# Two stores and then two loads from SP, in place of one store and one load, in a Fourier layer kernel

## The chip, the cores and the metric

The kernel runs on one core of one Trainium2 chip. The metric is the device time of one execution in microseconds (us); lower is better. Before the change it is 2514.75 us, the median of 3 runs (2506.57 to 2535.55).

## What is computed

One layer of a Fourier neural operator, over 16 images of 64 channels and 256 x 256 pixels in float32. Cut to what matters:

```python
x_ft = jnp.fft.rfft2(x, axes=(-2, -1))
top = jnp.einsum('bixy,ioxy->boxy', x_ft[:, :, :MX, :MY], w1)
bot = jnp.einsum('bixy,ioxy->boxy', x_ft[:, :, H - MX:, :MY], w2)
...
x_spec = jnp.fft.irfft2(out_ft, s=(H, W), axes=(-2, -1))
x_loc = jnp.einsum('oi,bixy->boxy', conv_w, x) + conv_b[None, :, None, None]
h = jax.nn.gelu(x_spec + x_loc + x, approximate=False)
g = h.reshape(B, GROUPS, C // GROUPS, H, W)
mu = g.mean(axis=(2, 3, 4), keepdims=True)
var = g.var(axis=(2, 3, 4), keepdims=True)
g = (g - mu) / jnp.sqrt(var + EPS)
return g.reshape(B, C, H, W) * gn_w[None, :, None, None] + gn_b[None, :, None, None]
```

The normalisation needs the mean and the variance over a whole image, so no pixel of an image can be written out before the last pixel of that image has been through the gelu.

## The kernel before

**Stages.** The kernel reads the input twice. The first stage reads all 16 images and keeps only the low Fourier modes. A short middle stage multiplies these by the weights and writes the mixed modes to a scratch tensor in device memory. The last stage, which is the longest and the one the change is in, reads every image again, adds the inverse transform to the 1x1 convolution, applies the gelu, normalises and writes the result.

**Tiles and ring.** In the last stage an image is 16 tiles (`TILES`) of 128 partitions x 2048 float32 values, 1 MB each, in device memory as on chip. A tile is loaded into one of 20 places (`RING = NX + TILES`): the 4 places called `x_tiles` (0 to 3) and the 16 called `home` (4 to 19). It is computed there in place, normalised in place, and stored from there. So a place can take a new tile as soon as the store of its old tile has landed. The tile that replaces tile t of image b is the one 20 tiles later: tile t+4 of image b+1.

**Who does what on a tile.** PE waits for the load (`ring_in`), multiplies the tile by the convolution matrix (L522) and adds the inverse transform of the modes (L526). ACT applies the gelu and puts the result back into the tile's place (L618). DVE takes statistics of it (L719). After the 16th tile of an image a short chain over DVE, PE and POOL (L722 to L733, L501, L507, L769) makes a scale and a shift for each channel, and DVE then normalises the finished image's tiles (`norm`, L697), two ahead of the tile whose statistics it takes for the next image. Each `norm` raises the semaphore `normed` by one.

**What sets the order of the transfers.** SP issues all transfers of the stage, in the order in which its program is written, and it is one queue. `store(b, t)` (L368 to L374) waits for `normed` to reach the tile's number, and then issues the store (L373), which raises `stored` of its place when it has landed. `load(b, t)` (L325 to L332) waits until the store that last used the place has landed (the wait is L330), and then issues the load (L331). `next_load(b, t)` is the load of the tile that replaces tile t of image b, and does nothing past the last image. `stores_and_loads(b, more)` is SP's program for one image: first eight fetches of 64 KB of the modes of the image after next (`fetch_modes`, L360, behind a wait for `permuted` at L397), then the 16 stores, with the replacing loads one tile behind. While SP waits at any of these, nothing that stands behind in its program is issued.

Of the kernel before, what the change touches and what calls it, by code (L numbers as in the profile page):

```python
# [59 lines left out]
TILES = HH * W // TILE  # L60
# [6 lines left out]
QUAD = 4  # L67
JJ = 2
LEAD = 2
RING = NX + TILES  # L70
PHASES = 5
HC = C // JJ
# [69 lines left out]
def fno_layer(nc, x, w1_re, w1_im, w2_re, w2_im, conv_w, conv_b, gn_w, gn_b, const, out):  # L142
    ctx = ExitStack()
    with ctx:
# [6 lines left out]
        def sem(name):  # L151
            return ctx.enter_context(nc.semaphore(name))
# [60 lines left out]
        x_in = [sem(f"x_in{i}") for i in range(NX)]  # L213
        ring_in = [sem(f"ring_in{i}") for i in range(RING)]
        w_in = [sem(f"w_in{i}") for i in range(3)]
# [30 lines left out]
        sp_turn = sem("sp_turn")  # L246
        stored = [sem(f"stored{i}") for i in range(RING)]


        def at_ring(b, t):  # L250

            i, j = (0, b) if isinstance(b, int) else b
            b = PHASES * i + j
            return b, (TILES * j + t) % RING, RING // PHASES * i + (TILES * j + t) // RING

# [17 lines left out]
        def _(sp):  # L273
# [51 lines left out]
            def load(b, t):  # L325

                b, r, uses = at_ring(b, t)
                if not at_start(uses):
                    sp.wait_ge(stored[r], 16 * uses)
                    sp.sem_inc(sp_turn, 1)  # L330
                sp.dma_start(ring[r], x_b[:, bass.ds(b, 1), t * TILE:(t + 1) * TILE]  # L331
                             .rearrange("p a n -> p (a n)")).then_inc(ring_in[r], 16)  # L332
# [4 lines left out]
            for j in range(STORES):  # L337
# [3 lines left out]
                first = MX_STORE * j if j < STORES // 2 else SLOTS - MX_STORE * (j - STORES // 2 + 1)  # L341
# [10 lines left out]
            def fetch_modes(b):  # L352

                src = scratch.rearrange("(r b) k n -> r b k n", r=2)
                for first in range(2):
                    for jj in range(JJ):
                        for r in range(2):
                            part = src[(r + first) % 2, bass.ds(b, 1)].rearrange("a k n -> (a k) n")
                            at = jj * C + r * SLOTS
                            sp.dma_start(raw[at:at + SLOTS, first].rearrange("p o k -> p (o k)"),  # L360
                                         part[:, jj * HC * MY:(jj + 1) * HC * MY]).then_inc(raw_in, 16)
# [6 lines left out]
            def store(b, t):  # L368

                b, r, _ = at_ring(b, t)  # L370
                sp.wait_ge(normed, TILES * b + t + 1)
                sp.sem_inc(sp_turn, 1)
                sp.dma_start(out_b[:, bass.ds(b, 1), t * TILE:(t + 1) * TILE]  # L373
                             .rearrange("p a n -> p (a n)"), ring[r]).then_inc(stored[r], 16)  # L374
# [9 lines left out]
            def next_load(b, t):  # L384

                b = (0, b) if isinstance(b, int) else b
                t += RING
                b = (b[0], b[1] + t // TILES)
                if not isinstance(b[0], int) or PHASES * b[0] + b[1] < B:
                    load(b, t % TILES)  # L390

            def stores_and_loads(b, more):

                if more:
                    n = at_ring(b, 0)[0]
                    sp.wait_ge(permuted, 2 * (n + 2))
                    sp.sem_inc(sp_turn, 1)  # L397
                    fetch_modes(n + 2)
                for t in range(TILES):
                    store(b, t)  # L400
                    if t:
                        next_load(b, t - 1)
                next_load(b, TILES - 1)

            stores_and_loads(0, True)
            with sp.Fori(0, 2) as i:
                for j in range(1, PHASES + 1):
                    stores_and_loads((i, j), True)
            for j in range(1, PHASES + 1):
                stores_and_loads((2, j), 2 * PHASES + j < B - 2)  # L410
            for r, done in enumerate(stored):
                sp.wait_ge(done, 16 * ((B * TILES - r - 1) // RING + 1))

# [223 lines left out]
        def _(dve):  # L637
# [48 lines left out]
            def low_parts(b, sl, jj):  # L686
                n = JJ * (SL * b + sl) + jj
                for q in range(QUAD):
                    dve.wait_ge(high, QUAD * n + q + 1)
                    part = [rows[sl % 2][32 * i:32 * i + 32].rearrange("p r (j q s) -> p j q r s", q=QUAD, s=2)  # L690
                            [:, 8 * jj:8 * jj + 8, q] for i in (0, 2)]
                    src = ps_slice[32 * q:32 * q + 32, jj, :].rearrange("p (j r s) -> p j r s", j=8, s=2)
                    nc.vector.tensor_tensor(part[1], src, part[0].bitcast(F32), ALU.subtract).then_inc(low, 1)  # L693

            def norm(image, t):
                _, r, _ = at_ring(image, t)
                nc.vector.tensor_scalar(ring[r], ring[r], scale, shift, ALU.mult, ALU.subtract).then_inc(normed, 1)  # L697

            def before(image):
                return (image[0], image[1] - 1) if isinstance(image, tuple) else image - 1  # L700

            def image(image, first, last):

                b = at_ring(image, 0)[0]
                if not first:
                    for t in range(LEAD):
                        norm(before(image), t)
                for t in range(TILES):
                    nxt = t // SL_TILES + 1
                    if t % SL_TILES < JJ and not (last and nxt == SL):  # L710
                        low_parts(b + nxt // SL, nxt % SL, t % SL_TILES)
                    if not first and t + LEAD < TILES:
                        norm(before(image), t + LEAD)
                    r = at_ring(image, t)[1]
# [112 lines left out]
```

## Time and profile before

| | |
|---|---|
| median of 3 runs | 2514.75 us (2506.57 to 2535.55) |
| profiled execution, its own time | 2526.83 us |
| its span in the trace | 2525.0 us |
| mean granted TensorE clock | 0.947 of full |
| PE busy | 2080.8 us (82%) |
| DVE busy | 1707.2 us (68%) |
| ACT busy | 1029.7 us (41%) |
| POOL busy | 651.0 us (26%) |
| moved by DMA | 837.15 MB, mean 332 GB/s |
| a 1 MB load into `home`, median from issue to landing | 9.0 us |
| a 1 MB store from `home`, median from issue to landing | 10.4 us |

The busy shares are means over stages with different limits, so the table alone doesn't say what bounds the stage that the change is in. That stage runs from the first store at 1066.6 us to the end; its transfers, its waits and its rates have to be read there.

### The profile page before, as it was taken

How to read it: one execution, taken by the hardware profiler on the slowest of the kernel's cores; microseconds unless marked ns; L12 is line 12 of the kernel's file. 1: busy time of each engine (PE TensorE's matmuls, PEld its weight loads, DVE VectorE, ACT ScalarE, POOL GpSimd, SP SyncE). 2: the span in 40 equal slices, each digit the busy share in tenths (PEclk: the TensorE clock that was granted, in tenths of full speed). 3: DMA queues.
4: the chain of work that ended last, by engine and by line, in shares of the span. 5: the costliest groups of instructions: out<-in, count | busy, mean ns of one | idle time of the engine just before them, and what ended most of it. 6: DMA issues, size and time to landing. Idle time of an engine off the chain costs nothing.

```text
span 2525.0 us, 31850 instructions
## 1 busy us (share of the span) xinstructions
PE 2080.8 (82%) x10308; PEld 1115.6 (44%) x10308; DVE 1707.2 (68%) x2244; ACT 1029.7 (41%) x1253; POOL 651.0 (26%) x306
## 2 busy tenths in 40 slices
PE   6867687676877897998998888989888998888891
PEld 1222222222322894555555544555555554555551
DVE  2423324332333115799899996999898999899895
ACT  0211112111121214665565554655655655655550
POOL 0000000000000003344444443444344444344340
PEclk9989999899999997999999988999999999999996
DMA  9999999999999757199999998999999999999998
GB/s 363 338 311 362 319 348 342 318 365 318 332 368 325 120 130 291 44 391 346 342 408 352 333 348 323 358 373 356 347 362 361 376 377 341 345 366 362 349 402 346
DMA packets 254157, 837.15 MB, mean 332 GB/s; under 512 B 19281, under 2 KB 52945, under 8 KB 188241
## 3 DMA queue, kind: packets, MB, share of 16 engines
q1 hardware_dynamic: 254032, 835.61, 91.8%
q8 instruction: 64, 1.05, 0.2%
q14 instruction: 61, 0.49, 0.1%
HBM read 562.91 MB, written 272.63 MB: 331 GB/s over the span
## 4 chain that ended last, share of the span: by engine, by line
DMA 45%; PE 27%; DVE 12%; issue 7%; SPq 5%; ACT 2%; POOL 1%; DVEq 0%; ACTq 0%; POOLq 0%
DMA out<-home 20%; DMA x_tiles<-in_x 16%; DMA out<-x_tiles 6%; PE ps_main L522 6%; PE ps_slice L426 6%; DVE stats L719 5%; PE ps_main L440 5%; SPq L281 3%; DVE row_modes L693 3%; DVE home L697 3%; PE ps_extra L426 2%; DMA home<-in_x 2%; PE ps_slice L472 2%; PE ps_main L472 2%; PE ps_main L526 2%
## 5 line engine op out<-in xcount | busy, mean ns | idle before, releaser
L522 PE MATMUL ps_main<-home,mix 128*128 128x512 f32 x1632 | 883.2, 623 | 104.2 <-DMA home<-in_x 76.0
L526 PE MATMUL ps_main<-idft_w,row_modes 128*128 128x256 f32 x2048 | 844.4, 494 | 0.0
L618 ACT ACTIVATE home<-ps_main,params 128x1024 f32<-128x1024 f32 x408 | 451.5, 1114 | 446.4 <-PE ps_main L526 444.1
L526 PEld LDWEIGHTS ps_main<-idft_w,row_modes 128*128 128x128 f32 x2048 | 399.8, 195 | 518.5 <-issue 518.5
L778 POOL CAST row_modes<-row_modes 32x2048 fp32r<-32x2048 f32 x128 | 254.9, 1991 | 1280.0 <-ACT row_modes L606 1262.7
L719 DVE BATCH_NORM_STATS2 stats<-home 128x6 f32<-128x512 f32 x816 | 504.5, 678 | 43.3 <-ACT home L618 43.1
L782 POOL CAST row_modes<-row_modes 32x2048 fp32r<-32x2048 f32 x128 | 354.2, 2767 | 318.0 <-DVE row_modes L693 312.4
L646 DVE STREAM_TRANSPOSE sums<-ps_slice 128x512 f32<-128x512 f32 x128 | 133.0, 1056 | 373.2 <-PE ps_main L440 231.9
L693 DVE TENSOR_TENSOR row_modes<-ps_slice,row_modes 32x512 fp32r<-32x512 f32 x512 | 352.7, 689 | 25.9 <-ACT row_modes L606 9.6
L426 PE MATMUL ps_slice<-x_tiles,dft_h 128*64 128x512 f32 x1024 | 254.2, 625 | 136.5 <-DMA x_tiles<-in_x 134.1
L606 ACT CAST row_modes<-ps_slice 32x512 fp32r<-32x512 f32 x512 | 308.6, 603 | 95.9 <-PE ps_slice L493 86.4
L572 ACT COPY spec<-cols 32x512 f32 x64 | 68.8, 1075 | 674.3 <-DVE cols L657 673.1
L697 DVE TENSOR_SCALAR home<-home,small 128x2048 f32<-128x2048 f32 x204 | 312.4, 1541 | 3.6
L522 PEld LDWEIGHTS ps_main<-home,mix 128*128 128x128 f32 x1632 | 258.2, 195 | 126.3 <-issue 68.6
L426 PE MATMUL ps_extra<-x_tiles,dft_h 128*64 128x512 f32 x1024 | 244.5, 603 | 71.9 <-DMA x_tiles<-in_x 69.6
L522 PE MATMUL ps_main<-x_tiles,mix 128*128 128x512 f32 x416 | 225.9, 625 | 20.7 <-DMA x_tiles<-in_x 13.6
L646 DVE STREAM_TRANSPOSE sums<-ps_extra 128x512 f32<-128x512 f32 x128 | 132.7, 1053 | 156.4 <-PE ps_extra L426 156.0
L426 PEld LDWEIGHTS ps_slice<-x_tiles,dft_h 128*64 128x64 f32 x1024 | 68.9, 141 | 317.1 <-issue 270.1
L426 PEld LDWEIGHTS ps_extra<-x_tiles,dft_h 128*64 128x64 f32 x1024 | 64.8, 136 | 242.3 <-issue 199.7
L493 PE MATMUL ps_slice<-idft_h,modes 64*128 64x64 f32 x2048 | 134.8, 283 | 37.8 <-DVE row_modes L693 23.0
L618 ACT ACTIVATE x_tiles<-ps_main,params 128x1024 f32<-128x1024 f32 x104 | 115.0, 1113 | 103.9 <-PE ps_main L526 103.3
L493 PEld LDWEIGHTS ps_slice<-idft_h,modes 64*128 64x128 f32 x2048 | 126.1, 195 | 47.1 <-issue 40.7
(50 smaller groups left out, 959.8 us busy)
## 6 DMA issues: line engine op xcount, KB each, us to landing
x_tiles<-in_x SPq DMA_DIRECT2D x512, 512.0 KB, 7.5
home<-in_x SPq DMA_DIRECT2D x204, 1024.0 KB, 9.0
out<-home SPq DMA_DIRECT2D x204, 1024.0 KB, 10.4
x_tiles<-in_x SPq DMA_DIRECT2D x52, 1024.0 KB, 8.5
out<-x_tiles SPq DMA_DIRECT2D x52, 1024.0 KB, 10.9
modes<-mixed_modes SPq DMA_DIRECT2D x128, 64.0 KB, 3.6
weights<-in_L_conv_w_re SPq DMA_DIRECT2D x3, 2048.0 KB, 20.1
weights<-in_L_conv_w_im SPq DMA_DIRECT2D x3, 2048.0 KB, 20.5
```

Of the source, the lines that this page charges most:

```text
L426: mm = pe.matmul(ps_tile[t % TURNS][g * NF:(g + 1) * NF, :], dft_h[:, r, :], x_t[:, g, :, r, :], start=(r == 0), stop=(r == 1))
L493: mm = pe.matmul(ps_slice[:, jj, i * 64:(i + 1) * 64], w, idft_h[half, sl * 64:(sl + 1) * 64], start=True, stop=True)
L522: pe.matmul(bank, mix[:], ring[r][:, o:o + BANK], start=True, stop=True, skip_group_check=True)
L526: mm = pe.matmul(bank[:, a * W:(a + 1) * W], rows[sl % 2][:, row, :], idft_w[:], start=False, stop=True, skip_group_check=True)
L606: nc.scalar.copy(dst, src).then_inc(high, 1)
L618: nc.scalar.activation(ring[r][:, o:o + GRP], ps_main[:, 2 * (g % 2):2 * (g % 2) + 2, :].rearrange("p a n -> p (a n)"), ACT.Gelu, bias=par ...
L646: nc.vector.transpose(dst, src).then_inc(a_turned, 1)
L693: nc.vector.tensor_tensor(part[1], src, part[0].bitcast(F32), ALU.subtract).then_inc(low, 1)
L697: nc.vector.tensor_scalar(ring[r], ring[r], scale, shift, ALU.mult, ALU.subtract).then_inc(normed, 1)
L719: nc.vector.bn_stats(stats[:, 2 * g + k, :], ring[r][:, o:o + BANK]).then_inc(bn, 1)
L778: nc.gpsimd.tensor_copy(part[1], part[0].bitcast(F32)).then_inc(copied, 1)
L782: nc.gpsimd.tensor_copy(part[3], part[2].bitcast(F32)).then_inc(copied, 1)
```

## The change

In `stores_and_loads`, SP's program for one image, the 16 stores and their replacing loads come in groups of two: two stores, then the two loads that replace these two tiles.

```diff
+AT_ONCE = 2
...
-                for t in range(TILES):
-                    store(b, t)
-                    if t:
-                        next_load(b, t - 1)
-                next_load(b, TILES - 1)
+                for first in range(0, TILES, AT_ONCE):
+                    for t in range(first, first + AT_ONCE):
+                        store(b, t)
+                    for t in range(first, first + AT_ONCE):
+                        next_load(b, t)
```

The new constant shifts the kernel's lines by one, so that L331 and L373 become L332 and L374. No other line changes, and the other engines' programs are the same.

SP's program at the start of the first image's stores, before. `out<-x_tiles` and `out<-home` are stores, `home<-in_x` and `x_tiles<-in_x` loads; the wait in brackets stands ahead of the instruction.

```order
L373 DMA out<-x_tiles 128x2048 [waits normed] x2
L331 DMA x_tiles<-in_x 128x2048 [waits stored0]
L373 DMA out<-x_tiles 128x2048 [waits normed]
L331 DMA x_tiles<-in_x 128x2048 [waits stored1]
L373 DMA out<-x_tiles 128x2048 [waits normed]
L331 DMA x_tiles<-in_x 128x2048 [waits stored2]
L373 DMA out<-home 128x2048 [waits normed]
L331 DMA x_tiles<-in_x 128x2048 [waits stored3]
L373 DMA out<-home 128x2048 [waits normed]
L331 DMA home<-in_x 128x2048 [waits stored4]
```

The same place after the change.

```order
L374 DMA out<-x_tiles 128x2048 [waits normed] x2
L332 DMA x_tiles<-in_x 128x2048 [waits stored0]
L332 DMA x_tiles<-in_x 128x2048 [waits stored1]
L374 DMA out<-x_tiles 128x2048 [waits normed] x2
L332 DMA x_tiles<-in_x 128x2048 [waits stored2]
L332 DMA x_tiles<-in_x 128x2048 [waits stored3]
L374 DMA out<-home 128x2048 [waits normed] x2
L332 DMA home<-in_x 128x2048 [waits stored4]
```

The store of tile 2 stood behind the wait for `stored0`; it now stands behind the waits for `stored0` and `stored1`. The store of tile 3 stands behind `stored1` in both.

The end of the first image, where SP goes on to the mode fetches of the next one, before.

```order
L331 DMA home<-in_x 128x2048 [waits stored12]
L373 DMA out<-home 128x2048 [waits normed]
L331 DMA home<-in_x 128x2048 [waits stored13]
L373 DMA out<-home 128x2048 [waits normed]
L331 DMA home<-in_x 128x2048 [waits stored14]
L331 DMA home<-in_x 128x2048 [waits stored15]
```

The same place after the change.

```order
L332 DMA home<-in_x 128x2048 [waits stored12]
L332 DMA home<-in_x 128x2048 [waits stored13]
L374 DMA out<-home 128x2048 [waits normed] x2
L332 DMA home<-in_x 128x2048 [waits stored14]
L332 DMA home<-in_x 128x2048 [waits stored15]
```

The last two loads stand together in both. What moved is that the load of tile 13's place now stands ahead of the store of tile 14, and no load stands between the stores of tiles 14 and 15.

## Rows read from the trace of the kernel before

**Rows 1.** Windows: busy us (xcount) per engine, PEclk, DMA share, GB/s.

```profile
1066.00:2483.00 1417.00, 1256.18 (x5727) 737.02 (x5725) 1305.14 (x1764) 802.39 (x942) 608.48 (x278) 0.95 0.96 358
974.00:1000.00 26.00, 25.57 (x111) 14.67 (x109) 18.04 (x29) 17.23 (x21) 8.64 (x5) 0.92 1.01 422
2492.00:2520.00 28.00, 0.00 (x0) 0.00 (x0) 9.61 (x8) 0.00 (x0) 0.00 (x0) 0.50 1.01 418
1663.00:1713.00 50.00, 48.95 (x224) 28.65 (x223) 49.18 (x67) 33.71 (x40) 24.88 (x12) 0.99 1.01 425
1848.00:1908.00 60.00, 51.93 (x231) 29.86 (x230) 58.31 (x79) 34.67 (x41) 28.58 (x13) 0.99 0.99 365
```

**Rows 2.** Waits, 1066 to 2483 us: waiter <- releaser: total us, times, longest.

```profile
SPq L330 <- DMA out<-home: 783.2, 188, 7.5
...
PE ps_main L522 <- DMA home<-in_x: 76.0, 66, 6.0
```

**Rows 3.** Timeline of SP, mid image: start us, duration us, the issue.

```profile
1854.13 0.33 SPq L373 DMA_DIRECT2D out<-home  x1
1859.70 0.35 SPq L331 DMA_DIRECT2D home<-in_x  x1
...
1864.76 0.35 SPq L331 DMA_DIRECT2D home<-in_x  x1
```

**Rows 4.** DMA issues, us to landing: the store at 1854.13, the load at 1859.70.

```profile
out<-home SPq DMA_DIRECT2D x1, 1024.0 KB, 10.4
...
home<-in_x SPq DMA_DIRECT2D x1, 1024.0 KB, 9.1
```

**Rows 5.** Timeline of SP: the first stores of images 0 and 15.

```profile
1066.64 0.36 SPq L373 DMA_DIRECT2D out<-x_tiles  x1
...
2482.86 0.33 SPq L373 DMA_DIRECT2D out<-x_tiles  x1
```

**Rows 6.** Timeline of SP: an image's first load and third store, images 0 and 14.

```profile
1070.61 0.34 SPq L331 DMA_DIRECT2D x_tiles<-in_x  x1
1072.15 0.33 SPq L373 DMA_DIRECT2D out<-x_tiles  x1
...
2405.70 0.34 SPq L331 DMA_DIRECT2D home<-in_x  x1
2406.15 0.37 SPq L373 DMA_DIRECT2D out<-home  x1
```

**Rows 7.** Landing of these four, then image 2's and 4's first loads.

```profile
x_tiles<-in_x SPq DMA_DIRECT2D x1, 1024.0 KB, 7.2
...
out<-x_tiles SPq DMA_DIRECT2D x1, 1024.0 KB, 8.1
...
home<-in_x SPq DMA_DIRECT2D x1, 1024.0 KB, 6.4
...
out<-home SPq DMA_DIRECT2D x1, 1024.0 KB, 8.4
...
home<-in_x SPq DMA_DIRECT2D x1, 1024.0 KB, 6.2
...
home<-in_x SPq DMA_DIRECT2D x1, 1024.0 KB, 8.5
```

**Rows 8.** Timeline of SP from image 7's last load to image 8's first.

```profile
1827.88 0.35 SPq L331 DMA_DIRECT2D home<-in_x  x1
...
1832.86 0.99 SPq L373 DMA_DIRECT2D out<-home  x2
1838.18 0.35 SPq L331 DMA_DIRECT2D home<-in_x  x1
...
1840.71 0.35 SPq L331 DMA_DIRECT2D home<-in_x  x1
```

**Rows 9.** DMA issues, us to landing: the loads at 1827.88 and 956.67.

```profile
home<-in_x SPq DMA_DIRECT2D x1, 1024.0 KB, 5.5
...
home<-in_x SPq DMA_DIRECT2D x1, 1024.0 KB, 4.9
```

## Prediction

> **What bounds the kernel now.** I read the windows first, because the stage that the change is in has another limit than the rest. Over that stage, 1066 to 2483 us, the DMA engines are busy 0.96 of the time and move 358 GB/s, while PE is busy 0.89 (1256 of 1417 us) and DVE 0.92 [rows 1]. That looks like a stage at the limit of its transfers, but 358 is a mean over two paces. In the stretch from 1663 to 1713 us the same mix of stores and loads moves 425 GB/s, and PE is then busy 0.98; from 1848 to 1908 us it moves 365 GB/s and PE is busy 0.87, at the same granted clock of 0.99 [rows 1]. The waits say the same: SP waits 783.2 us in this stage at L330 for the stores from `home` to land, 188 times, before it may issue a load, and PE waits 76.0 us for loads into `home` [rows 2]. So the transfers set the pace, and what slows them is not their bytes.
>
> What it is shows in the timeline of SP beside the times to landing. The store of 1854.13 lands 10.4 us later, at 1864.5, and SP issues the next load at 1864.76, 0.25 us behind it [rows 3, 4]. The load of 1859.70 was issued 4.8 us before that store landed, stands right behind it in the queue, and lands at 1868.8, 4.3 us after it [rows 3, 4]. At full pace a transfer lands about 2.5 us after the one ahead of it (1.05 MB at 422 GB/s for loads alone, 418 for stores alone [rows 1]). So a load loses about 1.8 us when it is issued too short a time before its turn. That is the quantity the change moves: how much work still stands in the queue when a load is issued.
>
> **The change, step by step.** It removes nothing: 256 stores and 236 replacing loads (256 less the 20 that the ring holds) are issued as before. It moves every even store past the landing wait of the odd store before it. Call two stores A and B, their loads a and b, and the next two stores C and D. Before, when A lands, B and an older load stand in the queue; SP adds a and C, and only then waits for B. After, when A lands, B alone is left; SP adds a and waits; when B has landed it adds b, C and D.
>
> *The load a.* The kernel before has this very state once per image: at an image's start two stores stand together, and the first load is issued when the first has landed, with the second alone ahead of it. In image 8 this load is issued at 1838.18 and the next, which waits for that second store, at 1840.71, 2.5 us later [rows 8]. There are fifteen such loads, the first at 1070.61 and the last at 2405.70 [rows 6]. They took 7.2 and 6.4 us to land; the shortest of the fifteen took 6.2 and the longest 8.5 [rows 7], and their mean is 7.1. So a lands about 7.1 us after A landed, and every pair now has such a load.
>
> *The load b.* It is issued 2.5 us after a, 4.6 us before a lands. No row of before has a load in just this place. Lower bound: it follows at full pace, 2.5 us behind a. Upper bound: it is late as the load of 1859.70 was, 4.3 us. The nearest row is the transfer that lands next behind each of the fifteen loads: the first of these, issued at 1072.15, took 8.1 us and the last, of 2406.15, took 8.4 [rows 6, 7], so they land 9.6 and 8.9 us after the load ahead of them was issued; over the fifteen this is 8.8 to 11.0, with a mean of 9.9. They are stores and b is a load, which is why the upper bound stays in the range; I take 9.9.
>
> *The stores C and D.* They are in the queue by 3.6 us, well ahead of their turn, and follow at full pace: C lands 2.5 us after b. Then the next a is issued, 0.25 us later. A round of two tiles takes 9.9 + 2.5 + 0.25 = 12.65 us.
>
> *Grouping by direction.* Two stores in a row and two loads in a row might also help the memory. The rows leave nothing to gain: one and one moves 425 GB/s at best, loads alone 422 and stores alone 418 [rows 1]. I cost it at 0.
>
> *The image's end.* An image has seven rounds and one boundary, from the load of tile 14 to the first load of the next image. The last load, b, lands at 9.9 us. In image 8 the last load lands at 1827.88 + 5.5 = 1833.4, and the next image's first load is issued at 1838.18, 4.8 us later, with eight mode fetches and one store between [rows 8, 9]. So the boundary takes 14.7 us. The normalisation is ready by then, since slower transfers leave the chain that makes the scale more time.
>
> *PE, ACT, DVE and POOL* have the same work. It stays hidden as long as a round takes over 9.9 us, the pace of the fast stretch, where PE is busy 0.98 [rows 1]; PE's waits for loads grow by what the rounds grow.
>
> *Sum.* An image then takes 7 x 12.65 + 14.7 = 103.3 us. Before, it takes (2482.86 - 1066.64) / 15 = 94.4 us [rows 5]. The difference of 8.85 us applies to 236 / 16 = 14.75 images: +130 us. The profiled execution took 2526.8 us, 12 above the median of 2514.75 and inside the spread of the runs; on the median the sum is **2645 us**.
>
> **The rivals.**
>
> *b is late too.* A round takes 7.1 + 4.3 + 2.5 + 0.25 = 14.15 us, the boundary 16.2, an image 115.3, and the change costs 307 us: 2820 us. For it speaks the load of 1859.70, which was issued 4.8 us ahead of its turn's start, about as b is. Against it: what stood ahead of that load was a store, and ahead of b is a load.
>
> *The queue's depth doesn't matter.* If 358 GB/s is what this core gets, any order that keeps the queue from running empty takes as long: no change, 2515 us. For it speaks the DMA share of 0.96, against it the 50 us at 425 GB/s in this very stage [rows 1]. The Trainium skill, HBM Reference, section Specifications (TRN2), has this as a rule: it gives about 358 GB/s as a core's effective rate, the very mean of the stage, and beside it about 425 GB/s for a core that streams alone. By the first figure the time would stay; the stretch at 425 GB/s agrees with the second.
>
> *Faster: a lands as on an empty queue.* The load of 956.67, with only fetches of 64 KB ahead of it, lands in 4.9 us [rows 9]. If a did so in spite of B, a round would take 4.9 + 2.5 + 2.5 + 0.25 = 10.15 us, the boundary 4.9 + 2.5 + 4.8 = 12.2, an image 83.3, and the kernel about 2350 us. It decides at the point where 8 x + 7 x 2.75 + 4.8 = 94.4, x being the time from a's issue to b's landing: x = 8.8 us, or 6.3 us for a with b at full pace behind it. For it speaks that the queue holds no second store to mix with; against it, that none of the fifteen loads behind one store came under 6.2, and that where one came early the next transfer was late (x never under 8.8).
>
> **How the numbers follow.** Forecast (x near 9.9): 0.68, with a range of its own from x of 9.4 to 10.5, 2585 to 2715 us. b late as well: 0.10. Depth doesn't matter, or x near 8.8: 0.13. Faster: 0.09. Slower by over 1% is then 0.78, within 1% (about 25 us, what a measurement of this kernel can tell from no change) 0.13, faster 0.09. The range reaches down to the case of no change and up to half of the way into the late b: 2510 to 2760 us leaves out the faster case and the upper part of the late one.
>
> **What would show it.** In the trace after: SP's load issues in pairs, 2.5 us apart, and a pair every 12.6 us in mid image; loads that land in about 7 us instead of 9.0 and stores in 9 and 11 us by turns; SP's waits for stores of about 10.9 us per pair, near 1290 us in all; the stage near 327 GB/s, no stretch of 50 us at 425; PE's wait for loads up by about 100 us. If pairs come every 11 us or less, a or b is sooner than I took it; if they come at 14 us, b is late; if the two stores of a pair are not issued together but wait for `normed`, the compute engines set the pace and the whole sum falls.

## The result, and the profile after

The changed kernel takes 2650.93 us (median of 4 runs, 2646.29 to 2652.36) against 2515.34 us before (the median with a fourth run): a ratio of 1.0541, 95% interval 1.0491 to 1.059. It is 136 us slower by these medians, and 125.5 us by the two profiled executions (2652.36 less 2526.83), from which the sums here are made; 130 us had been forecast.

The stage of the change, in the windows view of the kernel after (the columns are those of [rows 1]):

```profile
1063.00:2608.00 1545.00, 1312.20 (x5728) 765.24 (x5726) 1316.31 (x1763) 800.54 (x942) 606.47 (x278) 0.91 0.91 328
```

It is 1545 us long where it was 1416, moves 328 GB/s where it moved 358, and the DMA engines are busy 0.91 of it instead of 0.96. DVE has the same work as before, 1316 us. PE's busy time grew from 1256 to 1312 us at a mean granted clock of 0.91 instead of 0.95.

The timeline of SP in mid image, kernel after:

```profile
1852.37 2.79 SPq L332 DMA_DIRECT2D x_tiles<-in_x  x2
1855.39 0.94 SPq L374 DMA_DIRECT2D out<-home  x2
1864.73 2.81 SPq L332 DMA_DIRECT2D home<-in_x  x2
1867.77 0.94 SPq L374 DMA_DIRECT2D out<-home  x2
```

Loads and stores come in pairs, the two loads 2.4 us apart, the two stores 0.6 us apart, and a pair every 12.36 us here. What these four transfers took to land (the DMA issues of single transfers: the loads of 1852.37 and 1854.80, the stores of 1855.39 and 1855.98):

```profile
x_tiles<-in_x SPq DMA_DIRECT2D x1, 1024.0 KB, 5.9
...
x_tiles<-in_x SPq DMA_DIRECT2D x1, 1024.0 KB, 7.2
...
out<-home SPq DMA_DIRECT2D x1, 1024.0 KB, 9.1
...
out<-home SPq DMA_DIRECT2D x1, 1024.0 KB, 11.0
```

So they land at 1858.3, 1862.0, 1864.5 and 1867.0: the first load 5.9 us after its issue, the second 3.7 us behind it, and the two stores 2.5 us apart. The next load is issued 0.2 us after the first store landed.

The waits of SP and of PE, 1066 to 2600 us, kernel after, which answer to [rows 2]:

```profile
SPq L331 <- DMA out<-home: 944.0, 188, 9.8
SPq L331 <- DMA out<-x_tiles: 229.7, 48, 10.1
SPq L373 <- DVE x_tiles L698: 15.3, 4, 6.1
SPq L373 <- DVE home L698: 1.6, 2, 0.9
```

```profile
PE ps_main L523 <- DMA home<-in_x: 154.2, 65, 6.4
PE ps_main L523 <- DMA x_tiles<-in_x: 31.3, 13, 5.1
```

SP's waits for stores from `home` grew from 783.2 to 944.0 us, PE's waits for loads into `home` from 76.0 to 154.2 us. SP hardly waits for normalised tiles any more (17 us in all, where the kernel before waited 104 us from 1090 us on). The first stores of images 0 and 15, which answer to [rows 5]:

```profile
1064.03 1.61 SPq L374 DMA_DIRECT2D out<-x_tiles  x2
...
2608.43 1.59 SPq L374 DMA_DIRECT2D out<-x_tiles  x2
```

An image takes (2608.43 - 1064.03) / 15 = 103.0 us, where it took 94.4.

Where the loss sits can be added up from the timelines and the times to landing. In both kernels most stores land about 2.46 us behind the transfer ahead of them. What the 236 loads take beyond that is 197 us in all before and 331 us after. These 134 us are the whole loss: from the landing of its first store to that of its last, the stage grew by 128 us, from 1453.8 to 1581.9. So the change costs time because loads land late behind what stands ahead of them; the experiments ask what makes them late.

### The profile page after: what moved, and what is told of

It reads as the page before. It is cut to its first block, busy times and chain, and to the rows that moved or that the text cites. A ratio compares the mean times of both kernels' runs of the same rounds, so it can differ in the third digit from the quotient of the medians.

```text
span 2650.5 us, 31850 instructions
## 1 busy us (share of the span) xinstructions
PE 2139.1 (81%) x10308; PEld 1144.3 (43%) x10308; DVE 1719.0 (65%) x2244; ACT 1027.6 (39%) x1253; POOL 649.0 (24%) x306
## 4 chain that ended last, share of the span: by engine, by line
DMA 58%; PE 23%; SPq 7%; issue 5%; DVE 4%; ACT 1%; POOL 1%; DVEq 0%; ACTq 0%; POOLq 0%
DMA out<-home 34%; DMA x_tiles<-in_x 15%; DMA out<-x_tiles 7%; PE ps_slice L427 6%; PE ps_main L523 5%; PE ps_main L441 5%; SPq L282 3%; PE ps_extra L427 2%; PE ps_slice L473 2%; PE ps_main L473 2%; DVE home L698 1%; SPq L332 1%; SPq L374 1%; DMA home<-in_x 1%; SPq L361 1%
## 5 line engine op out<-in xcount | busy, mean ns | idle before, releaser
L523 PE MATMUL ps_main<-home,mix 128*128 128x512 f32 x1632 | 930.6, 654 | 175.2 <-DMA home<-in_x 154.2
L527 PE MATMUL ps_main<-idft_w,row_modes 128*128 128x256 f32 x2048 | 879.8, 513 | 0.0
L527 PEld LDWEIGHTS ps_main<-idft_w,row_modes 128*128 128x128 f32 x2048 | 417.4, 204 | 553.6 <-issue 553.6
L523 PEld LDWEIGHTS ps_main<-home,mix 128*128 128x128 f32 x1632 | 272.6, 206 | 192.3 <-issue 127.9
L523 PE MATMUL ps_main<-x_tiles,mix 128*128 128x512 f32 x416 | 232.9, 643 | 38.3 <-DMA x_tiles<-in_x 31.3
L494 PE MATMUL ps_slice<-idft_h,modes 64*128 64x64 f32 x2048 | 134.7, 283 | 31.5 <-DVE row_modes L694 14.5
L720 DVE BATCH_NORM_STATS2 stats<-x_tiles 128x6 f32<-128x512 f32 x208 | 129.4, 679 | 27.0 <-ACT x_tiles L619 27.0
```

The costliest lines, as they stand in the source:

```text
L494: mm = pe.matmul(ps_slice[:, jj, i * 64:(i + 1) * 64], w, idft_h[half, sl * 64:(sl + 1) * 64], start=True, stop=True)
L523: pe.matmul(bank, mix[:], ring[r][:, o:o + BANK], start=True, stop=True, skip_group_check=True)
L527: mm = pe.matmul(bank[:, a * W:(a + 1) * W], rows[sl % 2][:, row, :], idft_w[:], start=False, stop=True, skip_group_check=True)
L720: nc.vector.bn_stats(stats[:, 2 * g + k, :], ring[r][:, o:o + BANK]).then_inc(bn, 1)
```

## Experiments

Three theories were kept apart. **Lead**: a load costs time when too little stands ahead of it in the queue at its issue. **Grouping**: it is two transfers of one direction in a row that cost. **Depth doesn't matter**: the stage is at the limit of its bytes. All ratios are to the kernel before, as measured beside each run.

**One store, then its own load.** The same program with groups of one:

```diff
-AT_ONCE = 2
+AT_ONCE = 1
```

> Groups of one: each store is followed by its own replacing load, so the load is issued when nothing is left in the queue. If the lead of a load (what still stands ahead of it in the queue when it is issued) is what costs, each load lands 4.9 to 5.8 us after its issue and the next store 2.5 us later: 7.6 to 8.6 us per tile against 5.9 before, an image of 122 to 138 us, 2920 to 3150 us in all. If instead it is the grouping of two transfers of one direction that costs, nothing is grouped here and the time is that of before or less, 2515 us at most. If the queue's depth doesn't matter, 2515 us too.

Measured: 3278.8 us, ratio 1.3048 (1.2964 to 1.3133). The timeline of SP, and what the first two of these issues took to land:

```profile
1851.95 0.33 SPq L332 DMA_DIRECT2D home<-in_x  x1
1852.51 0.36 SPq L374 DMA_DIRECT2D out<-home  x1
1860.94 0.33 SPq L332 DMA_DIRECT2D home<-in_x  x1
```

```profile
home<-in_x SPq DMA_DIRECT2D x1, 1024.0 KB, 6.3
...
out<-home SPq DMA_DIRECT2D x1, 1024.0 KB, 8.2
```

A load on an empty queue lands after 6.3 us here, the store behind it 2.5 us later, and a tile takes 9.0 us. That is slower still than the 7.6 to 8.6 us expected, since I had taken 4.9 to 5.8 us for such a load. Nothing is grouped, and the transfers are the same. So the bytes don't set the time, and a loss needs no grouping; that grouping costs something in the changed kernel is not ruled out by this run.

**The loads one pair later.** Two and two as in the change, but the loads replace the pair of tiles before:

```diff
+                for t in range(0, TILES, 2):
+                    store(b, t)
+                    store(b, t + 1)
+                    if t:
+                        next_load(b, t - 2)
+                        next_load(b, t - 1)
+                next_load(b, TILES - 2)
+                next_load(b, TILES - 1)
```

> Two stores and two loads as in the change, but the loads replace the pair of tiles before, so that their stores have landed or nearly so when SP comes to them, and three to four transfers stand ahead of each load. Lead theory: all loads at full pace, about 2.5 us per transfer, until PE and DVE bound the stage; an image of 85 to 88 us, 2380 to 2430 us. Grouping theory: still groups of two, so as slow as the change, near 2650 us. Depth doesn't matter (358 GB/s is the limit): 2515 us.

Measured: 2564.98 us, ratio 1.0206 (1.0138 to 1.0274). Two thirds of the loss are gone, but no theory had this number. The waits of SP, 1064 to 2480 us:

```profile
SPq L372 <- DVE home L700: 782.4, 187, 13.3
SPq L372 <- DVE x_tiles L700: 241.7, 48, 36.5
SPq L330 <- DMA out<-home: 28.8, 18, 2.9
SPq L330 <- DMA out<-x_tiles: 7.8, 6, 1.9
```

SP no longer waits for stores to land (37 us), but 1024 us for normalised tiles. The loads stand behind the stores in SP's program and wait with them. This is a limit that the lead theory's 2380 to 2430 us left out. Added up as above, the late loads cost 107 us here, less than the 197 us of the kernel before, but the queue runs empty 24 times, which costs 119 us beyond full pace (3 times and 14 us before).

**One and one, the loads one tile later.**

```diff
                 for t in range(TILES):
                     store(b, t)
-                    if t:
-                        next_load(b, t - 1)
+                    if t > 1:
+                        next_load(b, t - 2)
+                next_load(b, TILES - 2)
                 next_load(b, TILES - 1)
```

> One store and one load by turns as before, but the load replaces the tile two places back instead of one. Lead theory: full pace as in the pairs moved later, an image of 85 to 88 us, 2380 to 2430 us. Grouping theory: no groups, as before, so 2515 us. Depth doesn't matter: 2515 us.

Measured: 2484.58 us, ratio 0.9892 (0.9826 to 0.9957): faster than both kernels, but by 36 us of the 85 to 135 expected. The waits of SP and the window of the stage:

```profile
SPq L372 <- DVE home L698: 738.4, 202, 8.0
SPq L372 <- DVE x_tiles L698: 248.3, 52, 36.5
SPq L330 <- DMA out<-home: 67.8, 24, 5.3
```

```profile
1066.00:2438.00 1372.00, 1247.88 (x5720) 732.52 (x5718) 1289.36 (x1761) 803.02 (x940) 608.86 (x278) 0.97 0.96 369
```

SP's wait has moved from the stores to DVE, which is busy 0.94 of the stage (1289 of 1372 us), PE 0.91. The kernel before was so near the bound of DVE that the longer lead gains 1% only. The late loads are not all gone either: SP, held up by DVE, still issues 88 of the 236 with less than 7 us to go on the transfer ahead, and the loads land 2.9 us behind it in the mean, where it was 3.3 us.

**Four and four.**

```diff
-AT_ONCE = 2
+AT_ONCE = 4
```

> Groups of four: four stores, then the four loads that replace them. Lead theory: when the first of four stores has landed, three still stand ahead of the first load (7.5 us), and each later load has three ahead too, so no load is late; 2400 to 2480 us, with some waits of the stores for the normalised tiles. Grouping theory: groups of four cost more than groups of two, over 2650 us. Depth doesn't matter: 2515 us.

Measured: 2553.61 us, ratio 1.0177 (1.0108 to 1.0246). Groups of four are faster than groups of two, against the grouping theory; the lead theory missed its number because SP waits for DVE again, as its waits show, and the queue runs empty 23 times (114 us):

```profile
SPq L373 <- DVE home L698: 719.6, 151, 13.0
SPq L373 <- DVE x_tiles L698: 187.8, 37, 19.2
SPq L331 <- DMA out<-home: 109.2, 72, 2.4
```

**Four orders without the compute bound.** To see the transfers alone, the next four kernels leave out half of the last stage's computation, with every transfer as it was. The edit, the same in all:

```diff
+PART = 256
...
-                    pe.matmul(bank, mix[:], ring[r][:, o:o + BANK], start=True, stop=True,
+                    pe.matmul(bank[:, 0:PART], mix[:], ring[r][:, o:o + PART], start=True, stop=True,
...
-                    for a in range(2):
+                    for a in range(1):
...
-                            nc.vector.bn_stats(stats[:, 2 * g + k, :], ring[r][:, o:o + BANK]).then_inc(bn, 1)
+                            nc.vector.bn_stats(stats[:, 2 * g + k, :], ring[r][:, o:o + PART]).then_inc(bn, 1)
...
```

The gelu and the normalisation take the same 256 columns. The order of the kernel before:

> The kernel before with half of the last stage's computation left out: of each 512 columns only the first 256 go through the matrix products, the gelu, the statistics and the normalisation; every transfer is as before, so only the transfers and their waits can set the pace. It is the reference point for the next three. Lead theory: loads are still issued about 4.8 us ahead of their turn and lose some time; 2430 to 2510 us, SP waiting for stores to land and hardly for normalised tiles. If PE and DVE set half of the pace of the kernel before, it is well under 2430 us.

The order of the change:

> The changed kernel with the same half of the last stage's computation left out. Lead theory: rounds of two tiles of 12.6 us as in the changed kernel, since no computation is in them: 2620 to 2650 us, 5 to 8% over the light kernel before. If the change costs time through the stores' wait for normalised tiles, most of the difference from the light kernel before is gone.

One and one with the load one tile later:

> One store and one load by turns, the load for the tile two places back, half of the last stage's computation left out. Lead theory: every load has 7 us or more ahead of it, so all transfers land 2.5 us apart, about 4.95 us per tile, an image of 82 to 86 us: 2340 to 2400 us. Depth doesn't matter: as the light kernel before.

Two and two with the loads one pair later:

> Two stores, then two loads for the pair of tiles before, half of the last stage's computation left out. Lead theory: groups of two are no handicap as long as the loads have their lead, so the same 2340 to 2400 us as one and one with a lag of two. Grouping theory: 2620 to 2650 us as the light changed kernel. If two loads in a row cost something even with a lead, in between: 0.5 to 0.7 us per pair would make 2400 to 2480 us.

Measured: 2452.32, 2625.05, 2347.76 and 2403.28 us (ratios to the full kernel before 0.9707, 1.0422, 0.9328 and 0.955, each within 0.007). The first three lie where the lead theory put them; the fourth lies 3 us above its range, at the foot of the range for two loads in a row that cost something. The window from 1066 to 2300 us of these four, in this order:

```profile
1066.00:2300.00 1234.00, 820.76 (x4344) 669.77 (x4342) 859.36 (x1573) 540.01 (x860) 482.81 (x255) 0.80 0.97 370
```

```profile
1066.00:2300.00 1234.00, 754.87 (x3859) 625.77 (x3858) 775.02 (x1404) 476.02 (x759) 425.24 (x227) 0.77 0.92 328
```

```profile
1066.00:2300.00 1234.00, 818.61 (x4646) 673.55 (x4644) 916.73 (x1703) 579.41 (x920) 517.88 (x270) 0.85 0.98 400
```

```profile
1066.00:2300.00 1234.00, 817.25 (x4529) 691.81 (x4528) 901.74 (x1643) 560.54 (x892) 500.05 (x264) 0.81 0.96 384
```

The change costs 173 us here (2625.05 - 2452.32, 7.0%), with 328 GB/s as in the full kernel: the loss is in the transfers, and halving the computation doesn't lift it. With their lead the same groups of two run at 384 GB/s and are 222 us faster. So four fifths of the distance from the changed order (2625) to the best one here (2348) is the loads' lead, 222 of 277 us; the other 55 us remain between two and two and one and one, both with a lead. The traces of these two kernels split them. The stores of a pair still wait 774 us for normalised tiles with two and two:

```profile
SPq L373 <- DVE home L702: 614.4, 152, 10.2
SPq L373 <- DVE x_tiles L702: 159.3, 35, 12.7
```

The queue runs empty 12 times there, against 2 with one and one, and that costs 35 us more. And its late loads cost 72 us instead of 43 (the other transfers give 9 us back). The loads behind a load make that difference: where the transfer ahead had 7 to 9 us to go, a load lands 3.2 us behind a load (41 of them) and 2.5 us behind a store (31). So two loads in a row do cost something even with a lead, some 30 us of the 277.

**The two loads of a pair in reverse.**

```diff
-                    for t in range(first, first + AT_ONCE):
+                    for t in reversed(range(first, first + AT_ONCE)):
                         next_load(b, t)
```

> Groups of two as in the change, with the two loads in reverse order: the load for the later store comes first, so both loads are issued together once both stores have landed, on an empty queue. It asks why the second load of a pair lands 4 us behind the first. If it is late because it is issued 2.5 us behind the first, only 3.4 us before the first lands, it has over 5 us here and lands 2.5 to 3.3 us behind it; the first takes 5.5 to 6.5 us, as a load on an empty queue does, and a round takes 0.25 + 6 + 3 + 2.5 + 2.5 = 14.2 us, an image 113 us, 2760 to 2830 us. If a second load lands 4 us behind the first whenever it is issued, a round takes 15.2 us and the time is 2860 to 2920 us.

Measured: 2819.5 us, ratio 1.123 (1.1164 to 1.1296). The timeline of SP, and what the two loads of 1848.55 and 1849.16 took to land:

```profile
1848.55 0.97 SPq L332 DMA_DIRECT2D home<-in_x  x2
1849.86 1.03 SPq L374 DMA_DIRECT2D out<-home  x2
1863.04 0.96 SPq L332 DMA_DIRECT2D home<-in_x  x2
```

```profile
home<-in_x SPq DMA_DIRECT2D x1, 1024.0 KB, 5.5
...
home<-in_x SPq DMA_DIRECT2D x1, 1024.0 KB, 8.7
```

A round takes 14.5 us. The time is in the range of the first of the two expectations (2760 to 2830), but by other parts: over its 118 pairs the first load lands after 4.9 us in the mean and the second 3.8 us behind it, not 2.5 to 3.3. So a second load is late behind a first one on an empty queue even when both are issued together. How much of that is its lead stays open: as the first load came sooner than expected, the second had 4.3 us ahead of it and not over 5, against 3.4 us in the changed kernel, where it lands 4.1 us behind.

**The change in half of each image.**

```diff
+                for first in range(0, TILES // 2, 2):
+                    for t in range(first, first + 2):
+                        store(b, t)
+                    for t in range(first, first + 2):
+                        next_load(b, t)
+                for t in range(TILES // 2, TILES):
+                    store(b, t)
+                    if t > TILES // 2:
+                        next_load(b, t - 1)
+                next_load(b, TILES - 1)
```

> The change in the first 8 tiles of each image alone, one store and one load by turns in the other 8. Each image has 4 of the 8 late pairs, so if the cost sits in each late pair by itself, about half of the 135 us: 2570 to 2600 us. If the stage as a whole is slowed by something that the grouping sets off (a phase, the granted clock, the compute engines), the time is at one of the ends, 2520 or 2650 us.

Measured: 2596.48 us, ratio 1.0328 (1.0264 to 1.0392), 82 us or 0.6 of the whole loss (66 to 99 us by the interval). Half of the pairs give about half of the cost, which fits a cost that sits in each of them, and rules out both ends, 2520 and 2650 us.

## Why the prediction came out as it did

The direction, the bound and the mechanism (loads that land late) held. That the time came within 6 us is in part luck: two terms of the round were wrong by over 1 us each, in opposite directions.

**The bound.** Held: the transfers set the pace of the changed stage. SP waits 1174 us for stores to land in the kernel after, and the light kernel with the same order moves the same 328 GB/s (327 had been forecast).

**The load a.** Mis-sized. It was to take 7.1 us, from the fifteen loads of before that stand behind one store. Over the 118 pairs after, it takes 5.9 us in the mean (worked out for each from its issue in the timeline and its time to landing; the one above took 5.9). The fifteen had a store issued 0.4 to 2.3 us behind them (0.8 in the mean), a has nothing behind it for 2.5 us. No run changed this alone, but two comparisons in the traces point to it. The same fifteen loads, each the first of its image, have the same lead in both kernels (one store with 2.5 and 2.4 us to go); they took 7.1 us before and take 5.6 us after. The first of them took 7.2 us [rows 7], and after the change, issued at 1068.01:

```profile
x_tiles<-in_x SPq DMA_DIRECT2D x1, 1024.0 KB, 5.6
```

And a load on an empty queue takes 6.3 us in the mean with a store issued 0.6 us behind it (groups of one), but 4.9 us with a load there (the loads in reverse). So the prediction took its price for a from rows in which a store stood close behind; that this could matter it named only in the faster rival.

**The load b.** Mis-sized the other way. It was to land 2.8 us behind a (9.9 less 7.1), with bounds of 2.5 and 4.3; it lands 4.1 us behind in the mean, near the upper bound. The row I leaned on was that of a store, and stores are not late behind a cold load: the store behind the load lands 2.5 us later in the kernel with groups of one. The run with the loads in reverse shows that a second load is late even if it is issued together with the first.

**Their sum**, the term that the forecast rested on, was 9.9 us and is 10.0. The two errors cancel, and nothing in the working says why they should: that is luck. Had either error stood alone, each of the eight pairs of an image would have been off by 1.2 to 1.3 us and the time by about 8 x 1.2 x 14.75 = 142 us.

**C, D and SP's 0.25 us.** Held: the stores land 2.5 us apart, and the next load is issued 0.2 us after C landed. A round takes 12.76 us, the mean over fourteen images of the time from an image's first load to that of its fifteenth tile, divided by seven; 12.65 had been forecast.

**The image's end.** 13.9 us in the mean (12.0 to 17.3) from the load of tile 14 to the next image's first load, where 14.7 had been forecast; this makes up for the rounds, 7 x 0.11 us longer. An image: 103.0 us against 103.3.

**Grouping by direction at 0.** As a gain it is not there. With the leads restored, two and two was 55 us slower than one and one in the light kernels, some 30 us of it in loads behind loads, so 0 was not safe as a bound on the side of a loss.

**PE, ACT, DVE and POOL.** PE's waits for loads rose by 96 us (154.2 + 31.3 less 76.0 + 13.6), about the 100 forecast. The statement that the other engines' work stays hidden down to rounds of 9.9 us is wrong: with one and one and the load one tile later, DVE already holds the stage. SP waits 987 us for it there, and an image takes 91.7 us, (2439.10 - 1064.32) / 15 by the first stores of images 0 and 15. The rows had it: DVE's busy time before is 1305.14 / 15 = 87.0 us an image [rows 1], or 10.9 us for each two tiles. It did no harm to a forecast of slower transfers, but the faster rival's image of 83.3 us and its 2350 us could not have been reached.

**The rivals.** *b is late too* came true in its mechanism and not in its price, because a was sooner. *The queue's depth doesn't matter* falls with the kernel with groups of one, at 1.30 times the time for the same transfers, and with the light kernels, which move 328 to 400 GB/s depending on the order alone. *Faster* falls with the result: a's 5.9 us is indeed below the 6.3 at which it was to decide, but b was not at full pace behind it, and the two together took 10.0, over the 8.8. The signs: SP's waits were to be about 1290 us and are 1174; the loads were to land in about 7 us and their median into `home` is 7.0, over two kinds of 5.9 and 7.5 us in the mean.

**HBM Reference of the Trainium skill**, section Specifications (TRN2): the Trainium skill gives about 358 GB/s as a core's share when both cores of a pair stream, and about 425 GB/s for a core that streams alone. This kernel runs on one core, so the first figure was no rule for it. The 358 GB/s of the stage before were no limit of it: the light kernel with one and one and the load one tile later holds 400 GB/s over 1234 us with stores and loads mixed, and the 50 us at 425 GB/s in the kernel before [rows 1] agree with the second figure.

## What to carry to other kernels

In an in-order queue that reuses its buffers, read for each load what still stands ahead of it at the moment its wait ends. In the kernel before, a load behind a store lost nothing when that store had 7 us or more to go, and 1 us and more with 2 to 5 us, so the load should replace a buffer whose store was issued one place earlier still, rather than the last one. Alternate the directions where you can: a load behind a load was late even with 7 to 9 us to go (3.2 us behind it). Before crediting the gain, look at which engine the issuing queue would wait for next: here it was DVE, at 0.92 busy, and the order that speeds the light kernel by 4% (2452 to 2348 us) speeds the full one by 1%.

## What was not expected of the hardware

Loads are late far sooner than stores. In every kernel here a store lands about 2.5 us behind the transfer ahead of it in the mean when it is issued 5 us or more before that one lands, be it a load or a store, and 2.6 to 2.7 us behind with 2 to 3 us to go in the kernels that have many of these; with less than 2 us to go stores are late too (3.4 us in the mean of 91 with the later loads and with groups of four). A load behind a store, in the kernel before, lands 2.4 us behind when the store has 7 us or more to go (26 loads), 3.6 us with 4.6 to 5 us to go (96 loads), and 4.6 us with 2 to 3 us to go (13 loads); each worked out from the load's issue and the two times to landing. The time to go is not all of it: in the kernel after, 111 loads with 2 to 3 us to go, and nothing issued behind them for 2.5 us, land only 3.6 us behind. And a cold start costs more than one load: of two loads issued together on an empty queue, the second lands 3.8 us behind the first, over 1 us more than the 2.5 us of full pace. What in the path from memory makes it so, the traces don't show.
